# Five attentions of a decoder with all 16 batches in one program, in place of loops of four batches with barriers

**Trace summary.** The page is one execution under the profiler, slowest core; times in us unless marked ns, Lnnn a source line. Parts: engine busy times, 40 slices in busy tenths (PEclk is TensorE's granted clock), DMA queues, the critical chain, the costliest instruction groups (busy, mean ns, idle before and its releaser), DMA issues. The chain is left out here.

```text
span 6070.2 us, 74097 instructions
## 1 busy us (share of the span) xinstructions
PE 5381.4 (89%) x28130; PEld 2892.7 (48%) x28130; DVE 3010.9 (50%) x6274; ACT 2216.9 (37%) x3896; POOL 1001.6 (17%) x1428
## 2 busy tenths in 40 slices
PE   6998799997998899999979978888889868997999
PEld 2444444443554455555543345554434337884443
DVE  4664533334665555555535545555755433344443
ACT  2332244442333444444433344441133213332434
POOL 1221100000222233333330024331000000000000
PEclk9998899997998999999989989996689968998999
DMA  2000000000000000000000000000000100000000
GB/s 74 1 0 1 1 0 0 0 0 17 1 0 1 1 1 1 1 1 1 1 16 1 0 34 1 1 1 1 1 1 0 46 0 1 0 1 1 0 0 14
DMA packets 9846, 34.16 MB, mean 6 GB/s; under 512 B 1196, under 2 KB 6828, under 8 KB 8516
## 3 DMA queue, kind: packets, MB, share of 16 engines
q1 hardware_dynamic: 8784, 28.17, 1.2%
q10 hardware_dynamic: 756, 1.80, 0.1%
HBM read 27.87 MB, written 2.10 MB: 5 GB/s over the span
## 5 line engine op out<-in xcount | busy, mean ns | idle before, releaser
L3044 DVE TENSOR_TENSOR hidden<-hidden,weight_wide 128x512 f32<-128x512 f32 (+1 forms) x736 | 508.3, 692 | 713.5 <-ACT hidden L2969 705.1
L2889 PE MATMUL expert_sum<-hidden,L_ffn_weights 128*128 128x512 f32 (+1 forms) x1600 | 857.2, 619 | 0.0
L2969 ACT ACTIVATE hidden<-hidden_up,L_ffn_weights 128x512 f32<-128x512 f32 x576 | 395.9, 687 | 636.5 <-PE hidden_up L2870 636.3
L2870 PE MATMUL hidden_up<-tokens_T,L_ffn_weights 128*128 128x512 f32 x1152 | 601.7, 605 | 0.0
L2889 PEld LDWEIGHTS expert_sum<-hidden,L_ffn_weights 128*128 128x128 f32 (+1 forms) x1600 | 282.4, 192 | 310.7 <-issue 278.2
L2870 PEld LDWEIGHTS hidden_up<-tokens_T,L_ffn_weights 128*128 128x128 f32 x1152 | 222.4, 195 | 275.4 <-issue 247.9
L2092 ACT ACTIVATE probs_T<-scores_T 128x1024 f32<-128x1024 f32 (+1 forms) x256 | 236.0, 922 | 317.5 <-PE scores_T L2080 316.6
L805 ACT ACTIVATE probs_T<-scores_T 128x1536 f32<-128x1536 f32 x128 | 185.7, 1451 | 416.7 <-PE scores_T L787 416.7
L737 DVE TENSOR_REDUCE negmax<-work 128x4 f32<-128x1024 f32 (+1 forms) x192 | 233.5, 1219 | 153.8 <-PE work L728 153.7
L3036 DVE TENSOR_TENSOR hidden<-hidden_up,gate 128x512 f32<-128x512 f32 (+1 forms) x224 | 154.6, 690 | 308.9 <-ACT gate L2964 308.3
L2132 PE MATMUL values<-probs_T,V 128*64 128x256 f32 (+1 forms) x2048 | 252.0, 366 | 50.9 <-ACT attn_out_T L2161 49.2
(11 more groups left out here) (445 smaller groups left out, 9533.5 us busy)
## 6 DMA issues: line engine op xcount, KB each, us to landing
L_ffn_weights<-L_ffn_weights_dram SPq DMA_DIRECT2D x1, 5244.0 KB, 16.9
L_ffn_weights<-L_ffn_weights_dram SPq DMA_DIRECT2D x1, 4184.0 KB, 18.1
L_ffn_weights<-L_ffn_weights_dram SPq DMA_DIRECT2D x1, 3108.0 KB, 13.6
L_ffn_weights<-L_ffn_weights_dram SPq DMA_DIRECT2D x1, 2276.0 KB, 9.3
L_xattn_weights<-L_xattn_weights_dram SPq DMA_DIRECT2D x1, 2124.0 KB, 8.8
L_xattn_weights<-L_xattn_weights_dram SPq DMA_DIRECT2D x1, 2115.0 KB, 7.5
out_dram<-X SPq DMA_DIRECT2D x1, 2048.0 KB, 8.7
L_attn_weights<-L_attn_weights_dram SPq DMA_DIRECT2D x1, 1184.5 KB, 5.3
```

The lines of the kernel that those rows point to most:

```text
L2870: nc.tensor.matmul(m.up_banks[j % 4][0:x.rows, :], x.up, mine, start=True, stop=True).then_inc(sem.hidden_full, 1)
L2889: nc.tensor.matmul(m.y_banks[g % 2][:, :], x.down, hidden[0:x.rows, j % RING, :], start=c == 0 and down_bias is None, stop=c == N - 1).the ...
L2969: nc.scalar.activation(hidden[0:x.rows, j % RING, :], m.up_banks[j % 4][0:x.rows, :], x.act, bias=0.0 if x.bias is None else x.bias).then_ ...
L3044: nc.vector.tensor_tensor(own, own, wide[0:x.rows, n % 3, :], ALU.mult).then_inc(sem.scaled, 1)
```

**Starting point.**

- time, median of 3 runs: 6071.38 us (6060.81 to 6086.23)
- the profiled execution's own time: 6071.88 us
- its span: 6070.2 us, 74097 instructions
- TensorE matmul busy: 5381.4 us (89%)
- TensorE weight load busy: 2892.7 us (48%)
- VectorE busy: 3010.9 us (50%)
- ScalarE busy: 2216.9 us (37%)
- GpSimd busy: 1001.6 us (17%)
- mean granted TensorE clock: 0.92
- instruction fetch queues: 205 packets of 3.36 MB and 101 of 0.83 MB

**Task.**

```python
x = x + L0_attn(layernorm(x), ...)         # narrow: 16 heads of 8, rotary, causal
x = x + L0_xattn(layernorm(x), ctx, ...)
x = x + L0_ffn(layernorm(x), ...)
x = x + L1_attn(layernorm(x), ...)         # narrow: 16 heads of 8, 4 key heads, ternary weights, causal
x = x + L1_xattn(ctx, layernorm(x), ...)   # wide: 16 heads of 64, keys from x and from ctx
x = x + L1_ffn(layernorm(x), ...)
x = x + L2_attn(layernorm(x), ...)         # wide: 16 heads of 64, one shared key head, causal
x = x + L2_xattn(layernorm(x), ctx, ...)
x = x + L2_ffn(layernorm(x), ...)
x = x + L3_attn(layernorm(x), ...)         # linear attention
x = x + L3_xattn(layernorm(x), ctx, ...)   # cross: 16 heads of 64 over 64 context rows
x = x + L3_ffn(layernorm(x), ...)
```

```python
q, k, v = projections(x_b)                 # x_b: 256 x 128, one batch
scores = einsum('bhsd,bhtd->bhst', q, k) * scale   # masked where causal
attn = softmax(scores, axis=-1)
out = einsum('bhst,bhtd->bhsd', attn, v) @ w_out
```

**Patch.** The three functions that drive the five attentions emit all phases of the 16 batches in one block. The loops, their registers and the barriers inside a stage go; the opening block of two prologue phases keeps its barrier in the wide and the cross form, and the narrow form has a single block. The lists of phases are otherwise what they were.

```diff
@@ def pipeline(m, emit):                        # L3_xattn
-    U = 4
-
-    def phases(first, left=U + 2):
-        return [((i % 2, first + i), ((i + 1) % 2, first + i + 1) if i + 1 < left else None,
-                 first + i + 2 if i + 2 < left else None) for i in range(U)]
-
     emit([(None, None, 0), (None, (0, 0), 1)])
     end_stage(m)
-    with m.nc.Fori(0, B // U - 1) as part:
-        emit(phases(part * U))
-        end_stage(m)
-    emit(phases(B - U, left=U))
+    emit([((i % 2, i), ((i + 1) % 2, i + 1) if i + 1 < B else None, i + 2 if i + 2 < B else None) for i in range(B)])
     end_stage(m)
@@ def narrow_pipeline(m, emit):                 # L0_attn, L1_attn
-    U = 4
-
-    def phases(numbers, first=None):
-        counts = dict(norm=0, tokens=0, rows=0, quads=0, late=0)
-        return [Phase(first, i, counts) for i in numbers]
-
-    emit(phases(range(-3, U)))
-    end_stage(m)
-    with m.nc.Fori(1, B // U - 1) as part:
-        emit(phases(range(U), part * U))
-        end_stage(m)
-    emit(phases(range(B - U, B + 1)))
+    counts = dict(norm=0, tokens=0, rows=0, quads=0, late=0)
+    emit([Phase(None, i, counts) for i in range(-3, B + 1)])
     end_stage(m)
@@ def wide_pipeline(m, emit):                   # L1_xattn, L2_attn
-    U = 4
-
-    def phases(first, left=U + 2, opening=False):
-        return [((i % 2, first + i), ((i + 1) % 2, first + i + 1) if i + 1 < left else None,
-                 first + i + 2 if i + 2 < left else None, None if opening and i == 0 else ((i + 1) % 2, first + i - 1))
-                for i in range(U)]
 
     emit([(None, None, 0, None), (None, (0, 0), 1, None)])
     end_stage(m)
-    emit(phases(0, opening=True))
-    end_stage(m)
-    with m.nc.Fori(1, B // U - 1) as part:
-        emit(phases(part * U))
-        end_stage(m)
-    emit(phases(B - U, left=U))
-    end_stage(m)
-    emit([(None, None, None, (1, B - 1))])
+    emit([((i % 2, i), ((i + 1) % 2, i + 1) if i + 1 < B else None, i + 2 if i + 2 < B else None,
+           ((i + 1) % 2, i - 1) if i else None) for i in range(B)] + [(None, None, None, (1, B - 1))])
     end_stage(m)
```

**Effect.** The edit saved 1.3% of the run time.

| | before | after |
|---|---|---|
| time, median of 4 runs each | 6069.83 us (6060.81 to 6086.23) | 5991.94 us (5988.17 to 5993.36) |
| ratio after to before, 95% interval | | 0.9868 [0.9846, 0.9889] |
| span of the profiled execution | 6070.2 us | 5991.6 us |
| TensorE matmul busy | 5381.4 us | 5350.1 us |
| TensorE idle (span less busy) | 688.8 us | 641.5 us |

A forecast was written before the change was run, and what follows sets the result against it. TensorE was taken to bound all five attentions; barrier savings of 11, 27, 25, 37 and 5 us sum to 105, and 6071 less 105 gives 5966 us, range 5925 to 6045.

The forecast's parts named there:

- a barrier costs a pause and then a slow clock: At the 17 inner barriers of five attentions: TensorE drains and refills, then runs at half clock for some microseconds; 105 us.
- straight code (16 batches without a stop) would keep the clock: In all five attentions without inner barriers: no slow clock was counted against the 105 us saved.
- The rival: Second wide attention falls to about 0.50 clock for 300 us of matmuls, losing some 150 us: 6115 us; slower, chance 0.07.
- the loops themselves save little: In the attentions' loops: loop and address registers save little, since TensorE hides them; no size given.
- First wide attention: Its four barriers: 5.7 plus 3.4 less 1.9 us, three times, and a few for the last output: 25 us.
- The barrier ahead of the last output: In each wide attention, one barrier after the three between groups: a few us in the first, 3 in the second.
- Second wide attention: Its four barriers: 16 us at the worst, 9 at the two others and 3 at the end: 37 us.
- First narrow attention: Its three barriers: 1.7 us idle each and 5.2 us of clock at one only: 11 us.
- The second narrow attention: Its three barriers: 0.4 us idle plus 8.6 us of clock, three times: 27 us.
- the cross attention: The last cross attention's three barriers: 2.6 less 0.8 us, three times: 5 us.

**Why the prediction was right, and where its terms were off.**

The main cause of the 78 us is that TensorE no longer has to stop between blocks of four batches. In the profile it is idle for 47.3 us less (688.8 to 641.5), and the same 28130 matmuls are busy for 31.3 us less (5381.4 to 5350.1), since a stop often put its clock to the lower level: in the kernel before that happened at 10 of the 15 barriers between blocks, for 3 to 17 us. The pauses of TensorE at these 15 barriers add up to 45.7 us. The step from batch to batch away from the barriers is the same to 0.1 us, but for one step that is 4.8 us longer after the change.

**That a barrier costs a pause and then a slow clock: right.** At the three inner barriers of the second narrow attention TensorE paused for 1.9 to 2.3 us, and the steps there were 38.8, 37.4 and 37.5 us against 27.2: some 10 us for a pause of two. With TensorE alone made to wait for 1.5 to 2.0 us at six places of the narrow attentions, and no barrier of the other engines, the changed kernel went from 5974.5 to 6027.7 us, 53 us for about 11 us of pauses. With 20 barriers more, a kernel whose blocks are written out without loops went from 6045.9 to 6138.3 us in one run. So the stop of TensorE is enough to bring the cost back there; that the other engines drain and the semaphores are cleared is not needed for it.

**That straight code (16 batches without a stop) would keep the clock: right in four of the five stages.** The forecast counted no slow clock without barriers. The rival was that a stage without barriers can run at half clock, as one stage of this kernel does (0.50 in 20 us with 19.8 us busy). The second wide attention, for which it was feared, shows 1.00 from one end of its steady run to the other, with 16 to 18 us busy in each 20. The second narrow attention did not quite keep it. In the first profile of the changed kernel the clock fell there once, at 1856 us, for 10.2 us in which TensorE was busy without a break; in a second profile of the same kernel it fell twice so, at 1607 and 1856 us. Each fall made a step of 32.0 us out of one of 27.2. So a fall needs no stop, what sets off such a fall stays open, and part of a long step need not be the barrier's: in the 38.8 us step of the kernel before, the clock fell a second time 25 us behind the barrier, without a pause.

**That the loops themselves save little: the step that failed.** With the loops written out and every barrier kept the kernel took 6045.9 us, 0.9946 [0.9925, 0.9966] of the time before. So the loops are about 0.5%, where the whole change gave 1.3% in the first runs and 1.9% on the chip of this run. The reason given was that TensorE hides the work on addresses, which is so inside a block. The jump was overlooked: at the jump back of the second wide attention's loop TensorE stood idle for 9.55 us, of which 4.47 remained when the same barrier stood in straight code; in the first wide attention it was 5.65 and 2.10 us. In another profile with the loops kept the two waits were 8.00 and 6.00 us. The narrow and the cross attentions lose 0.1 to 0.5 us at these places. A turn of the second wide attention's loop has 1962 TensorE records in the trace, of the first wide one's 3863, of the others 1465 to 1530. What the instruction queues moved in the kernel before shows the difference. These are the second wide attention's first turn and its second, which the jump back leads to (packets, MB, share of the DMA engines' time):

```profile
q8 instruction: 7, 0.11, 0.3%
q14 instruction: 5, 0.04, 0.1%
```

```profile
q8 instruction: 10, 0.16, 0.5%
```

The second turn of the first wide attention moved 17 packets. The second turns of the narrow and the cross attentions moved none at all. In the two long waits packets of 16 KB start at 3844.54, 3844.90 and 2602.36 us. So the two long loops fetched their code again and the short ones did not; that the wait is this fetch is read from these times, not from a run of its own. The Trainium skill (Runtime: NRT & Kernel Launch, section Instruction fetch mechanics) says that a taken branch to a page of code outside those at hand stops the engine until that page is fetched, and gives TensorE's store 2048 instructions. The waits here agree in kind: only the two longest turns have them, though the turn of 1962 records lies just under that figure. The shorter pauses make up 12.6 us of the 34; the rest goes with a mean granted clock of 0.923 in place of 0.920, and why the clock fell less often is not settled.

**The sizes: 105 us forecast, 90 us in the long steps, 82 us in the five stages, 79 us in the span.** Three terms were off.

- First wide attention: 25 us forecast, 13.8 us in the steps, 11.7 us in the stage. All three barriers were sized by one window, which held the jump back of the loop: 6.9 us there, 3.4 and 3.5 at the other two. The barrier ahead of the last output, forecast at some 3 us, brought nothing: from the last batch's copy to its end the stage took 54.5 us before and 55.8 after. TensorE's first products behind that barrier, before and after:

```profile
3148.95 1.87 PE L2185 MATMUL work<-sum_parts,pick 128*128 128x256 bf16 x8 [4.46 <-PEq L128]
```

```profile
3102.30 1.89 PE L2166 MATMUL work<-sum_parts,pick 128*128 128x256 bf16 x8 [3.56 <-DVE sum_parts L2154]
```

Without the barrier TensorE still waited 3.56 us for VectorE's `sum_parts`, in place of 4.46.
- Second wide attention: 37 forecast, 28.9 in the steps, 30.5 in the stage. Here the worst was kept apart, but read from a 20 us window it came to 16 and was 13.0; the others were put at 9 and were 7.7 and 8.2, and the barrier ahead of the last output at 3 and brought 1.2. The forecast added the idle time and the lost clock of that window, and part of the clock was lost while TensorE did nothing (the third figure from the end of each line is the granted clock):

```profile
3840.00:3842.00 2.00, 0.00 (x0) 0.00 (x0) 1.90 (x4) 0.00 (x0) 0.00 (x0) 0.58 0.00 0
3842.00:3844.00 2.00, 0.00 (x0) 0.00 (x0) 0.58 (x2) 0.00 (x0) 0.00 (x0) 0.50 0.00 0
3844.00:3846.00 2.00, 0.00 (x0) 0.00 (x0) 0.00 (x0) 0.00 (x0) 0.00 (x0) 0.50 0.10 16
3846.00:3848.00 2.00, 0.00 (x0) 0.00 (x0) 0.00 (x0) 0.00 (x0) 0.00 (x0) 0.50 0.00 0
```

  In these four lines 3.8 us of clock are counted a second time. That the term still came as near as it did is partly luck.
- First narrow attention: 11 forecast (its terms give 10.3), 9.6 in the steps, but only 4.1 in the stage. 6 us were lost in its opening, whose code is the same. Its first products on the timeline of the kernel before, and then of the kernel after:

```profile
61.44 1.26 PE L724 MATMUL work<-K_slots,QK_T 32*128 32x512 f32 x4
62.63 0.60 PE L728 MATMUL work<-mask_rows,identb 128*128 128x512 bf16 x2
```

```profile
60.72 2.08 PE L705 MATMUL work<-K_slots,QK_T 32*128 32x512 f32 x4
62.73 1.03 PE L709 MATMUL work<-mask_rows,identb 128*128 128x512 bf16 x2
```

Four equal products took 1.26 us in one profile and 2.08 in the other: TensorE came to full clock at different moments, 61.8 us into the span in the first (with a fall from 72.0 to 92.5 us) and 101.6 us in the second. The second batch of this stage was reached 109.8 us into the span before and 115.7 us after, and in four other profiles with the same opening after 110.0, 110.8, 115.3 and 124.5 us, with and without barriers further on. So this loss is chance of the single profile and no price of the change. The Trainium skill (TensorE: Matmul & The Clock Gate, section What's actually happening) says that the number of slow matmuls at a kernel's start varies from run to run; the six openings agree.

The second narrow attention (27 forecast, 32.1 in the steps, 30.6 in the stage) and the cross attention (5, 5.8 and 5.0) came out near the forecast. The stages whose code is the same took 2805.5 us before and 2808.8 after, and 2794.2 in the second profile of the changed kernel, so some 15 us of any single difference in span are their chance.

**What to carry to other kernels.**

Here a barrier on the engine that bounds the time cost the pause, and then what the clock took: in the narrow attentions a pause of 1.3 to 2.3 us cost between 1.2 and 15 us. Read the price from the step between equal instructions of neighbouring batches, at each barrier by itself, and not from a wide window around the worst one, which mixes in other idle time and a loop's jump. If a hardware loop has to stay, look at the bounding engine's first instruction behind the jump back: an idle time ended by "issue" holds the jump's own price, which is what it exceeds the wait at the same barrier in straight code by: 3.5 to 5 us for the two long bodies here. Then see whether the instruction queues move code again in the second turn: the short bodies here moved none and lost 0.1 to 0.5 us.

**What the runs showed of the hardware.**

- Equal pauses of TensorE had different ends: behind two pauses of 1.78 us in the second narrow attention, with blocks of two batches, the clock was 0.64 and 1.00 over 20 us. In the narrow attentions a clock that had fallen behind a stop stayed at 0.50 for 7 to 21 us over these runs although TensorE was busy: the window 1720 to 1740 of the kernel before has it busy for 19.64 us of 20 at 0.57.
- The clock also fell without a stop: three times in two profiles of the changed kernel, for 10.2 us each, with TensorE busy in all of that time.
- The spread of the time goes with the clock. Of 19 runs of the kernel before on one chip the fastest took 6054 us at a mean granted clock of 0.923 and the slowest 6117 us at 0.913. Four runs of the changed kernel on another occasion took 5969 to 5982 us; that fewer stops make the time less spread is not shown by so few.
- A loop's second turn moved no code over the instruction queues where a turn has 1465 to 1530 TensorE records, and 10 and 17 packets of 16 KB where it has 1962 and 3863.
- Straight code for 16 batches was fetched without a wait of TensorE that shows in the steps, while the instruction queues moved 3.67 and 0.95 MB in place of 3.36 and 0.83 MB.
